# Four-layer graph network: the slot's 26 target numbers packed into five words, slot sums 128 columns apart

## What was changed

A slot's row of the table becomes five 32-bit words. The first holds twelve 2-bit bank numbers, the next three hold six 9-bit cell numbers, the last holds eight 3-bit places of the tiles. TensorE loads five words and takes each field out with a mask and, where it is needed, a shift. So that a tile's place only has to be shifted, the eight sums of a slot lie 128 columns apart in banks 6 and 7 (97 used of each 128) and no longer 97 apart, four to a bank. VectorE packs the words when it makes the tables.

```diff
-        ROW = PER_SLOT + PER_SLOT // 2 + GT
-        pe_rows = tab[0:1, 0:GROUPS * ROW // 2].bitcast(U16)
+        ROW = 2 + PER_SLOT // 4
+        pe_words = tab[0:1, 0:GROUPS * ROW].bitcast(I32)
...
-        message_sums_of = [banks[6 + i][:, 0:HELD] for i in range(2)]
+        message_bank = psum[:, 6 * BANK:8 * BANK]
+        message_sums = message_bank.rearrange("p (i w) -> p i w", w=P)[:, :, 0:RS]
...
+            def field(word, low, wide, to):
+                part = word & ((1 << (low + wide)) - (1 << low))
+                part = part << (to - low) if low < to else part >> (low - to) if low > to else part
+                return part
+
             def targets_of(G, pairs):
-                lo = 0 if pairs else ROW - GT
-                v = values_of(pe, pe_rows, G * ROW + lo, ROW - lo, 0, 8 * BANK)
+                lo = 0 if pairs else ROW - 1
+                v = values_of(pe, pe_words, G * ROW + lo, ROW - lo, 0, (1 << 24) - 1)
...
-                return ([nc.s_assert_within(a, 0, 4 * BANK, ...)
-                         for a in v[0:PER_SLOT]] if pairs else [],
...
+                return ([nc.s_assert_within(field(v[0], 2 * k, 2, 10), 0, 4 * BANK,
+                                            ...) for k in range(PER_SLOT)] if pairs else [],
+                        [nc.s_assert_within(field(v[1 + k // 2], 9 * (k % 2), 9, 0), 1, CELLS + 1,
+                                            ...)
+                         for k in range(PER_SLOT // 2)] if pairs else [],
+                        [nc.s_assert_within(field(v[-1], 3 * j, 3, 7), 0, 2 * BANK - P,
+                                            ...) for j in range(GT)])
...
                 for i in range(2):
-                    nc.tensor.matmul(message_sums_of[i], no_row[:, :], col_no[:, 0:HELD], start=True, stop=True)
+                    nc.tensor.matmul(message_sums[:, 4 * i:4 * i + 4, :], no_row[:, :],
+                                     col_no[:, 0:4 * RS].rearrange("p (i w) -> p i w", i=4), start=True, stop=True)
...
-                    nc.tensor.matmul(psum[:, bass.ds(at[j], RS)], onehot[:, g % 2, j * P:(j + 1) * P], rows[:, g, j, :],
+                    nc.tensor.matmul(message_bank[:, bass.ds(at[j], RS)], onehot[:, g % 2, j * P:(j + 1) * P], rows[:, g, j, :],
...
+                then(V.scalar_tensor_tensor(word, digit[:, :, PER_SLOT - 1], 4.0, digit[:, :, PER_SLOT - 2], ALU.mult, ALU.add))
+                for k in reversed(range(PER_SLOT - 2)):
+                    then(V.scalar_tensor_tensor(word, word, 4.0, digit[:, :, k], ALU.mult, ALU.add))
...
-                a = acc_and_n[:, bass.ds(b * RS, GT * RS)].rearrange("p (i w) -> p i w", i=2)
-                V.tensor_tensor(a, a, cell_sums[:, 6:8, 0:HELD], ALU.add).then_inc(sums_kept, 1)
+                a = acc_and_n[:, bass.ds(b * RS, GT * RS)].rearrange("p (i w) -> p i w", w=RS)
+                V.tensor_tensor(a, a, message_sums, ALU.add).then_inc(sums_kept, 1)
```

More of the change, by code:

```diff
@@ L230, in build @@
         TABLES = 1552
-        assert GROUPS * (PER_SLOT + PER_SLOT // 2 + GT) // 2 <= TABLES and TABLES * 4 + (PAIR_RING - HERE) * one_pair <= W * 4
+        assert GROUPS * (2 + PER_SLOT // 4) <= TABLES and TABLES * 4 + (PAIR_RING - HERE) * one_pair <= W * 4
         ring = [(stage_f, i * one_pair) for i in range(HERE)] \
@@ L243, in build @@
         group_base = tile_rows[:, 0:PAIRS].bitcast(F32)
-        ROW = PER_SLOT + PER_SLOT // 2 + GT
-        pe_rows = tab[0:1, 0:GROUPS * ROW // 2].bitcast(U16)
[L246 to L250, removed]
+        ROW = 2 + PER_SLOT // 4
+        pe_words = tab[0:1, 0:GROUPS * ROW].bitcast(I32)
+        pe_word = pe_words.rearrange("a (s w) -> a s w", w=ROW)
+        tile_base = tab[0:1, TABLES:TABLES + T].bitcast(I32)
         pair_cell, pair_bank = (tab[0:1, TABLES + T + i * TAKE:TABLES + T + (i + 1) * TAKE].bitcast(I32) for i in range(2))
-        assert TABLES + T + 2 * TAKE <= W and TABLES + 2 * T <= W and PAIRS <= 2 * T
+        assert TABLES + T + 2 * TAKE <= W and PAIRS <= 2 * T
         cell_ends = record_row[0:1, 0:CELLS]
@@ L356, in build @@
         HALF = GC // 2
-        HELD = GT // 2 * RS
-        message_sums_of = [banks[6 + i][:, 0:HELD] for i in range(2)]
+        message_bank = psum[:, 6 * BANK:8 * BANK]
+        message_sums = message_bank.rearrange("p (i w) -> p i w", w=P)[:, :, 0:RS]
+        assert GT * P == 2 * BANK and RS <= P and CELLS + 1 < 512 and IN_FLIGHT <= 4 and 2 * PER_SLOT <= 24 and 3 * GT <= 24
         def tile_sum(g, j):
@@ L1208, in _, with sum_messages @@
             pe.wait_ge(pairs_known, 1)
+            def field(word, low, wide, to):
+                part = word & ((1 << (low + wide)) - (1 << low))
+                part = part << (to - low) if low < to else part >> (low - to) if low > to else part
+                return part
             def targets_of(G, pairs):
-                lo = 0 if pairs else ROW - GT
-                v = values_of(pe, pe_rows, G * ROW + lo, ROW - lo, 0, 8 * BANK)
+                lo = 0 if pairs else ROW - 1
+                v = values_of(pe, pe_words, G * ROW + lo, ROW - lo, 0, (1 << 24) - 1)
                 known = "the tables are bounded when they are made"
-                return ([nc.s_assert_within(a, 0, 4 * BANK, skip_runtime_bounds_check_because=known)
-                         for a in v[0:PER_SLOT]] if pairs else [],
[L1216 to L1221, removed]
+                return ([nc.s_assert_within(field(v[0], 2 * k, 2, 10), 0, 4 * BANK,
+                                            skip_runtime_bounds_check_because=known) for k in range(PER_SLOT)] if pairs else [],
+                        [nc.s_assert_within(field(v[1 + k // 2], 9 * (k % 2), 9, 0), 1, CELLS + 1,
+                                            skip_runtime_bounds_check_because=known)
+                         for k in range(PER_SLOT // 2)] if pairs else [],
+                        [nc.s_assert_within(field(v[-1], 3 * j, 3, 7), 0, 2 * BANK - P,
+                                            skip_runtime_bounds_check_because=known) for j in range(GT)])
+            def sum_messages(g, G, at):
                 pe.wait_ge(sums_kept, G + 1)
@@ L1246, in _ @@
                 for g in range(SLOTS):
-                    message_sums(g, it * SLOTS + g, targets_of(it * SLOTS + g, False)[2])
+                    sum_messages(g, it * SLOTS + g, targets_of(it * SLOTS + g, False)[2])
             at_round = 0
@@ L1254, in _ @@
                         pair_sums((it + at_round) * (SLOTS * PER_SLOT) + g * (PER_SLOT), q, at)
-                        message_sums(g, G, tiles_at)
+                        sum_messages(g, G, tiles_at)
                 at_round += rounds
@@ L1695, in _ @@
                 of_slots = slice(LAG * SLOTS + i * TAKE // PER_SLOT, LAG * SLOTS + (i + 1) * TAKE // PER_SLOT)
[L1696 to L1700, removed]
+                digit = pair_bank.rearrange("a (s k) -> a s k", k=PER_SLOT)
+                word = pe_word[:, of_slots, 0]
+                then(V.scalar_tensor_tensor(word, digit[:, :, PER_SLOT - 1], 4.0, digit[:, :, PER_SLOT - 2], ALU.mult, ALU.add))
+                for k in reversed(range(PER_SLOT - 2)):
+                    then(V.scalar_tensor_tensor(word, word, 4.0, digit[:, :, k], ALU.mult, ALU.add))
+                then(V.tensor_scalar(pair_cell, pair_cell, 1.0, None, ALU.add))
+                number = pair_cell.rearrange("a (s k) -> a s k", k=PER_SLOT)
+                for k in range(0, PER_SLOT, 4):
+                    then(V.scalar_tensor_tensor(pe_word[:, of_slots, 1 + k // 4], number[:, :, k + 3], 512.0,
+                                                number[:, :, k + 1], ALU.mult, ALU.add))
                 then(V.tensor_tensor(pair_cell, tile_no[0:1, 0:TAKE], banks[2][0:1, 0:TAKE], ALU.subtract))
@@ L1707, in _ @@
                                  slot_base.unsqueeze(2).broadcast_to([1, T // GT, GT]), ALU.subtract))
[L1708 to L1711, removed]
+            base = tile_base.rearrange("a (s j) -> a s j", j=GT)
+            word = pe_word[:, :, ROW - 1]
+            then(V.scalar_tensor_tensor(word, base[:, :, GT - 1], 8.0, base[:, :, GT - 2], ALU.mult, ALU.add))
+            for j in reversed(range(GT - 2)):
+                then(V.scalar_tensor_tensor(word, word, 8.0, base[:, :, j], ALU.mult, ALU.add))
             then(V.memset(no_row[:, :], 0.0))
```

## The computation

```python
h = jnp.maximum(_layernorm(x, axis=-1), 0.0)
# first layer: edges sorted by dst
msg  = jax.nn.relu(h[src] + edge_attr @ We + be)
aggr = jax.ops.segment_sum(msg, dst, num_segments=x.shape[0])
h = h + aggr
h = jax.nn.relu(h @ W1 + b1) @ W2 + b2
...                                    # batch norm, relu, x = x + h
# second and fourth layer: the same edges, messages scaled by degrees
msg = h[src] * norm[:, None]
out = jax.ops.segment_sum(msg, dst, num_segments=n)
```

## The kernel as it stood

| | before |
|---|---|
| time, median of 3 runs | 8769.42 us (8762.87 to 8791.37) |
| the profiled execution: its own time, span | 8758.26 us, 8756.5 us |
| mean granted TensorE clock | 0.753 |
| PE busy | 5354.0 us (61%) |
| PEld (weight loads) busy | 4323.8 us (49%) |
| DVE busy | 2652.7 us (30%) |
| ACT busy | 1599.3 us (18%) |
| POOL busy | 3339.2 us (38%) |
| first layer's rounds in the span | about 1745 to 3338 us |

### Its profile

One profiled execution on the slowest core, in us unless ns is written; L12 is line 12 of the kernel. 1 busy time (PEld: TensorE's weight loads), 2 busy tenths in 40 slices (PEclk: granted clock), 3 DMA queues, 4 the chain that ended last, 5 costly groups with the idle time before them and its releaser, 6 DMA issues.

```text
span 8756.5 us, 136970 instructions
## 1 busy us (share of the span) xinstructions
PE 5354.0 (61%) x45326; PEld 4323.8 (49%) x45327; DVE 2652.7 (30%) x5935; ACT 1599.3 (18%) x3464; POOL 3339.2 (38%) x3295
## 2 busy tenths in 40 slices
PE   4444444256665556895434346343443999999998
PEld 3222222133333334884323234232333999999998
DVE  4100000267776665213222223222224111111111
ACT  1111111002455552012111112111110000000000
POOL 2354545565555540004666663666663000000000
PEclk7555555567777777997666667666665999999999
DMA  6111111622233332443222225222223666666665
GB/s 242 37 44 40 43 41 42 56 66 72 77 85 83 83 82 76 146 142 126 61 70 61 70 61 127 58 65 69 61 66 72 198 198 199 199 199 199 198 198 165
DMA packets 531455, 914.61 MB, mean 104 GB/s; under 512 B 223436, under 2 KB 365789, under 8 KB 530221
## 3 DMA queue, kind: packets, MB, share of 16 engines
q1 hardware_dynamic: 285688, 621.27, 23.0%
q0 software_dynamic: 104896, 162.89, 9.4%
q10 hardware_dynamic: 140646, 128.06, 4.7%
HBM read 705.38 MB, written 205.67 MB: 104 GB/s over the span
## 4 chain that ended last, share of the span: by engine, by line
PE 49%; another core or an unknown queue 20%; issue 14%; DVE 8%; DVEq 4%; ACT 3%; DMA 1%; POOL 1%; ACTq 0%; SPq 0%; POOLq 0%
PE bank L1366 27%; PE bank L1240 6%; PE bank L1311 3%; DVEq L516 2%; PE bank L1084 2%; PE bank L1392 2%; DVE edge_sums L1801 2%; PE bank L1343 1%; PE bank L1229 1%; PE bank L1384 1%; PE bank L1134 1%; PE bank L1146 1%; PE bank L1149 1%; PE bank L1130 1%
## 5 line engine op out<-in xcount | busy, mean ns | idle before, releaser
L734 POOL DMA_INDIRECT rows<-relation_table,staged_rows x1664 | 1680.7, 1010 | 1704.2 <-DMA staged_rows<-table_rows_of_tiles 1213.6
L1366 PE MATMUL bank<-own_term,h_transposed 128*128 128x192 f16 x16464 | 1377.2, 246 | 81.5 <-DVE own_term L1928 45.0
L1366 PEld LDWEIGHTS bank<-own_term,h_transposed 128*128 128x128 fp8e4 x16464 | 1363.8, 98 | 82.8 <-issue 82.0
L734 POOL DMA_INDIRECT rows<-node_table,records_in x832 | 899.2, 1081 | 731.5 <-PE bank L1229 479.2
L719 POOL DMA_INDIRECT rec_dst<-staged_records,staged_record_rows x781 | 753.2, 964 | 898.2 <-ACT staged_record_rows L842 514.3
L1366 PE MATMUL bank<-own_term,staged_records 128*128 128x192 f16 x12348 | 1032.4, 246 | 0.0
L1366 PEld LDWEIGHTS bank<-own_term,staged_records 128*128 128x128 fp8e4 x12348 | 1020.0, 98 | 0.0
L1801 DVE TENSOR_TENSOR edge_sums<-edge_sums,bank 128x96 f32 x1664 | 421.4, 253 | 1743.2 <-remote 792.6
L1311 PE MATMUL bank<-rows,onehot 128*128 128x96 f32 x3328 | 572.9, 336 | 349.2 <-issue 152.8
L1240 PE MATMUL bank<-staged_records 128*128 128x448 f16 x1152 | 427.7, 556 | 498.8 <-DVE own_term L1749 390.7
L1311 PEld LDWEIGHTS bank<-rows,onehot 128*128 128x128 f32 x3328 | 529.2, 245 | 408.1 <-issue 407.7
(11 more groups left out here) (321 smaller groups left out, 5924.9 us busy)
## 6 DMA issues: line engine op xcount, KB each, us to landing
h_transposed<-edge_counts SPq DMA_DIRECT2D x280, 784.0 KB, 4.2
staged_records<-edge_counts SPq DMA_DIRECT2D x210, 784.0 KB, 4.2
h_transposed<-edge_counts_T SPq DMA_DIRECT2D x56, 784.0 KB, 4.3
rec_dst<-records_in SPq DMA_DIRECT2D x80, 520.0 KB, 11.4
records_in<-rec_dst SPq DMA_DIRECT2D x104, 400.0 KB
edge_counts_T<-staged_records ACTq DMA_DIRECT2D x343, 112.0 KB
staged_records<-edge_counts_T ACTq DMA_DIRECT2D x49, 784.0 KB
edge_counts<-staged_records ACTq DMA_DIRECT2D x49, 784.0 KB
```

Of the source, the lines that this page charges most:

```text
L734: pool.indirect_dma_start(out=rows[:, g, j, 0:D], out_offset=None, in_=source, in_offset=at(ap=index(g, j), axis=0)).then_inc(gathered[g], 16)
L1366: last = nc.tensor.matmul(banks[j][:, 0:2 * D], slots[c][:, at:at + P], z[:, c * SB + i, :], start=(c == 0 and i == 0), stop=(c == SG - 1 ...
```

## Measured

New time over old: 1.005, so close to no change.

The changed kernel took 8822.92 us, the median of 38 runs (8763.17 to 8874.9), against 8773.65 us for the kernel before in the 38 runs beside them (8747.87 to 8799.13). The ratio is 1.005, with a 95% interval of 1.0038 to 1.0061: slower by 0.5%.

The account below looks back on a forecast made before the run. VectorE was to become the bound once TensorE's load shrank: 56 waits times 2.0 us is 112 us, scaled to 141 us, with some 6 us of tables against it; 135 us less, 8635 us, between 8575 and 8725 us.

Parts of the forecast that it names:

- The load: TensorE, before a slot's first pair sum: 26 numbers take 6357 ns; five words about 1.2 us, so 5.1 us a slot leave.
- The fields: TensorE's sequencer: some 49 masks and shifts at 51 ns, 2.5 us a slot, leaving TensorE at least 2.6 us ahead.
- The step that failed: First-layer rounds: VectorE becomes the bound and gives back its message-sum wait, mean 2.0 us; clean slot about 12.2 us.
- The strongest way to the other side: Pairs recompute fields for both matmuls, 0.1 us each: slot 2.1 us longer, 96 slots 200 us, 8970 us; slower 0.06.
- VectorE's new tables: VectorE's table making: about 17 more short instructions per third, some 6 us in all.
- The spacing of 128 columns: Message sums' layout: the new spacing leaves the counts of columns and elements alone.

## Review

### Why the prediction was wrong

The forecast was 8635 us, 1.6% faster, between 8575 and 8725 us; measured were 8822.92 us, 0.5% slower.

**The load was read rightly.** It was said to cost 0.24 us a number, 6.36 us a slot for 26, and to be what held TensorE before its first pair although the trace blamed VectorE. In the changed kernel the load took 1.23 us, and the gap ahead of the first pair fell from 5.13 to 1.96 us in the slots compared.

**The fields were held to be free, and on TensorE's path they are not.** The forecast priced them at 2.5 us a slot and then let them vanish, since TensorE would be ahead anyway. Masking the 26 numbers at use in the kernel before, with nothing else changed, took 8931.09 us, a ratio of 1.0166: 145 us, 1.5 us a slot. The size of one operation (51 ns assumed, 58 ns measured) was about right. Loading 5 words in place of 26 numbers with masks present gives back only the difference between 1.0166 and 1.005, some 100 us, of the 5.1 us times 96 slots that leave the load.

**The step that failed is the next one: that VectorE, once the bound, would run a clean slot in 12.2 us and hand back all of its wait for the message sums.** The 12.2 was a slot of 14.25 us less the mean wait of 2.0, as if VectorE did nothing in that wait. Its sequencer, which loads a tile number and forms addresses for each pair, was left out. In the kernel before, the pairs right behind the wait start 0.58 us apart and the later ones 0.75 to 0.78:

```profile
2619.28 0.51 DVE L1747 TENSOR_SCALAR own_term<-column_numbers,table_rows_of_tiles,source_column 128x896 f16<-128x896 f16 x1
...
2619.86 0.51 DVE L1747 TENSOR_SCALAR own_term<-column_numbers,table_rows_of_tiles,source_column 128x896 f16<-128x896 f16 x1
...
2620.45 0.51 DVE L1747 TENSOR_SCALAR own_term<-column_numbers,table_rows_of_tiles,source_column 128x896 f16<-128x896 f16 x1
...
2621.20 0.51 DVE L1747 TENSOR_SCALAR own_term<-column_numbers,table_rows_of_tiles,source_column 128x896 f16<-128x896 f16 x1
...
2621.98 0.51 DVE L1747 TENSOR_SCALAR own_term<-column_numbers,table_rows_of_tiles,source_column 128x896 f16<-128x896 f16 x1
```

With VectorE's loads left out all pairs start 0.58 to 0.59 us apart in the median. So the sequencer seems to have run ahead during the wait, and a wait taken away comes back in part between the pairs. At most 8 of the 95 slots of any kernel with these loads took under 13.05 us. TensorE with its long load stood at 13.4 to 13.6 us when VectorE was relieved. The two limits lay almost side by side, and a long load that looked like 2.0 us of slack in VectorE was worth a few tenths of a microsecond.

**Beyond that, the idle time moved and did not go away.** In the changed kernel's rounds VectorE waited 129 us for other engines where it had waited 226, and idled 224 us with "issue", for nothing that the profile shows, where it had idled 114. With eight of TensorE's 26 loads taken away and nothing added, its wait for the message sums fell from 137.3 to 10.6 us and its idle time with "issue" rose from 134 to 269 us; the kernel became 0.64% slower. Most of the rise is of the size of single sequencer instructions that last 0.56 to 0.73 us: in the changed kernel they rose from 46 to 180 on VectorE, which adds 93 us, and from 76 to 326 on TensorE.

**The main cause of the measured outcome**: the pace falls to VectorE's sequencer as soon as TensorE's load is short, so what the load saves does not pay for the masks. It is shown by leaving out VectorE's 12 loads a slot, with the address operations and the fetching that hang on them. The kernel before then took 0.9987 of its time and the changed one 0.9901, so that the change gains 0.9% where it had lost 0.5%; eight loads less on TensorE then gain 1.5% where they had cost 0.64%. VectorE's idle time with "issue" is 1 to 3 us in all four of these kernels.

**The strongest way to the other side** was named, but with the wrong mechanism: operations recomputed for both matmuls at 0.1 us each, 8970 us. The masks were not computed twice (1152 in the pair loop for 1152 pairs), and the gain that should have covered them was lost at the second engine.

**Smaller terms.** VectorE's new tables were put at 6 us and took some 4 us more in the profiled execution. The spacing of 128 columns alone gave a ratio of 0.9992 (0.9976 to 1.0009), no difference, as forecast.

**What stays open.** What the sequencer instructions of 0.7 us are was not found, and they make up most of the idle time that came back. More than a third of them end within 40 ns of one on another engine (236 of 618 in the changed kernel's rounds), and in the slot read closely they follow one another at about 0.7 us. Whether recording has a part in them no run here tells; the median times of several executions moved the same way as the stages of single profiles (for eight loads less 56 us, and 88 us in the stage). Leaving out VectorE's loads also took away most of its fetching of instructions and nearly all of these long instructions on VectorE (on TensorE 289 stayed in the changed kernel), so that the runs do not part the loads' own time from the other two. TensorE's clock is a rival for part of the loss that no run tests: in the changed kernel the message sums met 2.4 GHz for 42% of their matmuls in place of 93%, 101 us more of TensorE's time. It cannot be the whole, since VectorE's waits for other engines fell by 97 us all the same.

### What to carry to other kernels

An engine that waits for another has as much slack as the wait only if its own next limit is known; its sequencer is one, and is read from the starts of its operations in a stretch without waits, not from its busy time. Right behind a wait they lie closer (0.58 us here against 0.78) and mislead. Packed fields are not free: price each mask at use as an instruction on the path, and ask what the other engine can do with the time before shortening a load. Where two engines stand within a few per cent of one another, relieve both, or expect nothing from one; here VectorE's missing loads gained 0.5% and TensorE's eight missing loads another 1.5%, where the latter alone lost 0.64%.

### What the runs showed of the hardware

- A load of registers costs 0.24 us a number on TensorE's sequencer (1.92 us for 8, 4.38 for 18, 6.36 for 26, 1.23 for 5) and 0.28 us for a single one on VectorE's.
- Register operations of 32 to 36 ns by their records start 92 to 97 ns apart on TensorE's sequencer where they follow one another closest and nothing is late; 26 masks a slot cost 58 ns of kernel time each.
- Less work on one engine's sequencer can make a kernel slower: 0.64% for eight loads less, in a pair of kernels that differ in nothing else.
- The granted clock moves with the idle time: with some 5 us of idle time ahead of a slot's first pairs 8% of their matmuls started at 2.4 GHz, with the shorter load 67%, while the message sums at the slot's end went from 93% to 42%.
- VectorE's code seems to be fetched anew in every round. In the kernel before it idles with "issue" right behind the branch of 21 of the 24 rounds, 66 us in all and mostly over 3 us each; without its 12 loads a slot that is gone. Instruction transfers on queue 14 from 1850 to 3230 us (packets, MB, share of 16 engines) in the changed kernel:

```profile
q14 instruction: 105, 0.86, 0.2%
```

and with VectorE's 12 loads a slot left out:

```profile
q14 instruction: 7, 0.06, 0.0%
```

The Trainium skill, Advanced Engine Details and Errata, section "ISA Cache", gives an engine other than TensorE room for 32 KB of instructions in two lines. That the transfers stop once the loop is shorter is in keeping with it, though the page's lines have 16 KB and these transfers 8 KB each; the length of the loop in bytes was not measured here.
